# Attention heads in pairs on two halves of the TensorE array, and one turn of four PSUM banks

**Trace summary.** One profiled execution on the slowest core, in us unless ns is written; L12 is line 12 of the kernel. 1 busy time (PEld: TensorE's weight loads), 2 busy tenths in 40 slices (PEclk: granted clock), 3 DMA queues, 4 the chain that ended last, 5 costly groups with the idle time before them and its releaser, 6 DMA issues. The chain is left out here.

```text
span 867.1 us, 14306 instructions
## 1 busy us (share of the span) xinstructions
PE 758.3 (87%) x4309; PEld 487.7 (56%) x4310; DVE 568.5 (66%) x1374; ACT 409.4 (47%) x891; POOL 244.5 (28%) x327
## 2 busy tenths in 40 slices
PE   4679999999999999999999999992779998999930
PEld 3576565655655656566455555431469975666610
DVE  7755868788696877876778787302584455566646
ACT  3124464556555656666466666691423322222203
POOL 6325182331351033107100010102027413233323
PEclk9659999999998999999799999996689999999975
DMA  4754325140062006002500000002998323232345
GB/s 126 186 142 111 75 61 160 38 116 20 2 153 67 1 2 146 2 2 60 136 1 2 1 2 1 2 1 90 334 277 288 105 63 93 83 100 92 91 136 185
DMA packets 46667, 76.99 MB, mean 89 GB/s; under 512 B 5983, under 2 KB 27231, under 8 KB 45743
## 3 DMA queue, kind: packets, MB, share of 16 engines
q1 hardware_dynamic: 37455, 57.72, 24.7%
q0 software_dynamic: 5184, 14.72, 5.0%
q10 hardware_dynamic: 3968, 3.80, 1.3%
HBM read 42.40 MB, written 33.45 MB: 87 GB/s over the span
## 5 line engine op out<-in xcount | busy, mean ns | idle before, releaser
L543 ACT ACTIVATE probs<-scores 128x512 f32<-128x512 f32 (+3 forms) x609 | 291.4, 536 | 200.2 <-PE scores L675 182.9
L767 DVE TENSOR_REDUCE mx<-max_ps 128x1 f32<-128x512 f32 (+3 forms) x576 | 308.9, 594 | 79.3 <-PE max_ps L637 78.4
L637 PE MATMUL max_ps<-k_stack,q_stack 96*128 96x512 f32 (+3 forms) x832 | 258.4, 371 | 12.9 <-DVE mx L767 5.7
L675 PE MATMUL scores<-q_stack,k_stack 98*128 98x512 f32 (+3 forms) x609 | 235.0, 397 | 6.9 <-DMA q_stack<-m_rows 4.0
L637 PEld LDWEIGHTS max_ps<-k_stack,q_stack 96*128 96x128 f32 x832 | 151.4, 202 | 133.0 <-DVE mx L767 80.9
L695 PE MATMUL pv_ps<-probs,v_ones 128*17 128x512 f32 (+3 forms) x1280 | 152.6, 550 | 2.2 <-ACT probs L543 1.4
L675 PEld LDWEIGHTS scores<-q_stack,k_stack 98*128 98x128 f32 x609 | 118.3, 197 | 48.4 <-ACT probs L543 26.9
L450 POOL TENSOR_SCALAR_AFFINE_SELECT probs<-probs 128x512 f32<-128x512 f32 x64 | 40.6, 635 | 346.1 <-ACT probs L543 346.1
L1139 POOL DMA_INDIRECT token_y<-ys,dest x47 | 45.5, 968 | 103.1 <-DVE ys L1504 51.5
L1261 PE MATMUL gu_ps<-w_up_sb,xg_t 128*128 x188 | 68.2, 486 | 0.5 <-ACT xg_t L1198 0.3
L761 DVE TENSOR_REDUCE mx<-max_ps 128x4 f32<-128x512 f32 x64 | 44.3, 692 | 35.9 <-PE max_ps L642 34.4
(11 more groups left out here) (172 smaller groups left out, 758.9 us busy)
## 6 DMA issues: line engine op xcount, KB each, us to landing
kq_split<-kq_stage SPq DMA_DIRECT2D x96, 128.0 KB, 2.4
k_stack<-kq_split SPq DMA_DIRECT2D x8, 768.0 KB, 6.1
q_stack<-kq_split SPq DMA_DIRECT2D x32, 192.0 KB, 4.5
xg<-slot_x SPq DMA_DIRECT2D x47, 130.0 KB, 2.1
slot_x<-blank SPq DMA_DIRECT2D x11, 520.0 KB, 7.5
w_up_sb<-w_up SPq DMA_DIRECT2D x4, 1408.0 KB
w_dn_sb<-w_dn SPq DMA_DIRECT2D x4, 704.0 KB
x_raw<-xT SPq DMA_DIRECT2D x4, 512.0 KB, 5.8
```

The lines of the kernel that those rows point to most:

```text
L543: nc.scalar.activation(probs[:, s % 2, h, off:CH], score_bank(n)[:, off:CH], ACT.Exp)\
L637: ins = nc.tensor.matmul(max_ps[:, n % MAX_BANKS, at:at + keys], q_stack[0:STACK, u % 4, h, tile * P:(tile + 1) * P], k_stack[0:STACK, pai ...
L675: nc.tensor.matmul(score_bank(n)[:, off:CH], k_stack[:, 2 * g + h // 2, b * P:(b + 1) * P], q_stack[:, u % 4, h, off:CH], start=True, stop ...
L767: last = nc.vector.tensor_reduce(mx[:, u % 2, h * TPC + tile, column:column + 1], max_ps[:, n % MAX_BANKS, at:at + keys], AX.X, ALU.max)
```

**Old kernel.**

| what | us |
|---|---|
| time before, median of 3 runs (868.66 to 873.62) | 868.88 |
| the profiled execution's own time | 868.87 |
| its span | 867.1 |
| PE (TensorE matmul) busy | 758.3 (87%) |
| PEld (TensorE weight load) busy | 487.7 (56%) |
| DVE (VectorE) busy | 568.5 (66%) |
| ACT (ScalarE) busy | 409.4 (47%) |
| POOL (GpSimd) busy | 244.5 (28%) |

**Computes.**

```python
q = (x @ Wq).reshape(B, S, HEADS, HEAD_DIM).transpose(0, 2, 1, 3)
c_kv = x @ Wkv_down
k = (c_kv @ Wk_up).reshape(B, S, HEADS, HEAD_DIM).transpose(0, 2, 1, 3)
v = (c_kv @ Wv_up).reshape(B, S, HEADS, HEAD_DIM).transpose(0, 2, 1, 3)
...
qf = jnp.concatenate([q_nope, q_rope], axis=-1)
kf = jnp.concatenate([k_nope, k_rope], axis=-1)
scores = jnp.einsum('bhqd,bhkd->bhqk', qf, kf) * scale
scores = jnp.where(causal, -jnp.inf, scores)
weights = jax.nn.softmax(scores, axis=-1)
out = jnp.einsum('bhqk,bhkd->bhqd', weights, v)
```

**Patch.** The stack of each head is now its own: 48 rows and two rows for the maxima, on partitions 0 to 49 for an even head and 64 to 113 for an odd one. The zero blocks are gone. A score or maxima matmul covers the rows of one head, and those of an even and the odd head are issued one after the other, into two banks. `max_ps` and `aux_ps` (three banks and one) become `turn_ps` with four banks, which maxima, projections, transposes and outputs take in turn in TensorE's order, up to the last unit's first step; from there on the three first banks go to the scores and the fourth to what is left. The key stack is loaded, and the maxima rows are written, by twice as many DMAs.

```diff
-STACK = 2 * SPLIT
-ROWS = STACK + 2
+ROWS = SPLIT + 2
+HALF_ROWS = P // 2
...
-MAX_BANKS = 3
+TURN_BANKS = 4
+LAST_MAX_BANKS = TURN_BANKS - 1
...
+    turns += [m for m in max_at[-1] if last_bank_at[m[0]] >= 0]
+    for s in range(END):
+        if s == first_step[UNITS - 1]:
+            first_alone = len(turns)
+        for banks, jobs in zip(quarters(max_at[s], 2), quarters(aux_at[s], 2)):
+            turns += banks + jobs
...
+    for n, turn in enumerate(turns):
+        bank = n % TURN_BANKS if n < first_alone else LAST_MAX_BANKS
+        turn_bank[turn], turn_before[turn] = bank, user.get(bank)
+        user[bank] = turn
...
-        k_stack = sb("k_stack", [ROWS, HEADS // 2, S], F32R)
-        q_stack = sb("q_stack", [ROWS, 4, GH, CH], F32R)
+        k_stack = sb("k_stack", [P, HEADS // 2, S], F32R)
+        q_stack = sb("q_stack", [P, 4, GH // 2, CH], F32R)
...
-        max_ps = ps("max_ps", [P, MAX_BANKS, CH])
+        turn_ps = ps("turn_ps", [P, TURN_BANKS, CH])
         pv_ps = ps("pv_ps", [P, CH])
-        aux_ps = ps("aux_ps", [P, CH])
...
+            def bank_free(turn):
+
+                before = turn_before[turn]
+                if before in max_no:
+                    pe.wait_ge(max_done, max_no[before])
+                elif before:
+                    wait_read(pe, before)
+                return bank_of(turn)
...
-            def max_bank(bank):
+            def max_pair(bank):
...
+                two = (bank, (u, h + 1, i, kb))
                 for tile, k0, keys, at in parts:
...
+                    first = at == parts[0][3]
+                    for par in range(2):
+                        dst = bank_free(two[par]) if first else bank_of(two[par])
+                        ins = nc.tensor.matmul(dst[:, at:at + keys],
+                                               q_stack[half(par, SPLIT), u % 4, h // 2, tile * P:(tile + 1) * P],
+                                               k_stack[half(par, SPLIT), pair, kb * CH + k0:kb * CH + k0 + keys],
+                                               start=first, stop=not masked, skip_group_check=len(parts) > 1)
...
-                nc.tensor.matmul(score_bank(n)[:, off:CH], k_stack[:, 2 * g + h // 2, b * P:(b + 1) * P],
-                                 q_stack[:, u % 4, h, off:CH], start=True, stop=True).then_inc(pe_scores, 1)
+                nc.tensor.matmul(score_bank(n)[:, off:CH], k_stack[half(h % 2), 2 * g + h // 2, b * P:(b + 1) * P],
+                                 q_stack[half(h % 2), u % 4, h // 2, off:CH], start=True, stop=True).then_inc(pe_scores, 1)
...
-                banks, jobs = quarters(max_at[s]), quarters(aux_at[s], 2)
-                for half in range(2):
-                    for h in (2 * half, 2 * half + 1):
-                        run_banks(banks[h])
-                        if s < NS:
-                            score_head(s, h)
-                    for job in jobs[half]:
+                banks, jobs = quarters(max_at[s], 2), quarters(aux_at[s], 2)
+                for pair in range(2):
+                    run_banks(banks[pair])
+                    if s < NS:
+                        score_head(s, 2 * pair)
+                        score_head(s, 2 * pair + 1)
+                    for job in jobs[pair]:
                         run_aux(job)
```

More of the change, by code:

```diff
@@ L69, in max_banks @@
         c = u // UNITS_PER_CHUNK
-        return [(u, h, i, kb) for h in range(GH) for i in range(TPC) for kb in range(c)] + \
-               [(u, h, n, c) for h in range(GH) for n in range(len(SHARED_BANKS) + 1)]
+        return [(u, 2 * pair + par, i, kb) for pair in range(GH // 2) for i in range(TPC) for kb in range(c)
+                for par in range(2)] + \
+               [(u, 2 * pair + par, n, c) for pair in range(GH // 2) for n in range(len(SHARED_BANKS) + 1)
+                for par in range(2)]
     def bank_parts(bank):
@@ L162, in quarters, with half, mx_rows @@
         return [items[len(items) * k // n:len(items) * (k + 1) // n] for k in range(n)]
+    turns = []
+    for job in prologue:
+        if job[0] == "maxima":
+            turns += [m for m in max_at[-1] if m[0] == job[1]]
+        turns.append(job)
+    turns += [m for m in max_at[-1] if last_bank_at[m[0]] >= 0]
[4 more added lines that the diff above has]
+            turns += banks + jobs
+    assert all(turn in aux_no for turn in turns[first_alone:])
+    turn_bank, turn_before, user = {}, {}, {}
+    for n, turn in enumerate(turns):
+        bank = n % TURN_BANKS if n < first_alone else LAST_MAX_BANKS
+        turn_bank[turn], turn_before[turn] = bank, user.get(bank)
+        user[bank] = turn
+    last_shared = [[j for j in turns[:first_alone] if j in of][-1] for of in (by_act, by_dve)]
+    def half(par, rows=ROWS):
+        return slice(HALF_ROWS * par, HALF_ROWS * par + rows)
+    def mx_rows(h):
+        return ((h % 2) * (GH // 2) + h // 2) * TPC
     kq_dram = nc.dram_tensor("kq_split", (NCH, 4, 2, 3, DH * GH, CH), F32, kind="Internal").ap()
@@ L233, in build_attention @@
         dve_consts = sem("dve_consts")
-        zeros_low = sem("zeros_low")
-        zeros_high = sem("zeros_high")
+        ones_low = sem("ones_low")
         ones_ready = sem("ones_ready")
@@ L264, in score_bank, with bank_of @@
         def score_bank(n):
-            k = (n - LAST) % (SCORE_BANKS + MAX_BANKS)
+            k = (n - LAST) % (SCORE_BANKS + LAST_MAX_BANKS)
             if n < LAST or k < SCORE_BANKS:
                 return scores[:, (n if n < LAST else LAST + k) % SCORE_BANKS]
[L269 to L276, removed]
+            return turn_ps[:, k - SCORE_BANKS]
+        def bank_of(turn):
+            return turn_ps[:, turn_bank[turn]]
         def wait_read(eng, job):
@@ L323, in load_q @@
                     src = kq_dram[c, 2 * m + 1, par].rearrange("copy (d j) n -> (copy d) j n", j=GH)
-                    sp.dma_start(q_stack[par * SPLIT:(par + 1) * SPLIT, u % 4, par::2, :].bitcast(F32),
-                                 src[:, j0 // 2:j0 // 2 + 2, :]).then_inc(q_stacked, 16)
+                    sp.dma_start(q_stack[half(par, SPLIT), u % 4].bitcast(F32), src[:, j0 // 2:j0 // 2 + 2, :]).then_inc(q_stacked, 16)
             def load_chunk(c):
@@ L350, in store_piece @@
                     sp.wait_ge(kq_stored[0], 16 * 6 * (piece // 2 + 1))
+                    if piece == 1:
+                        sp.wait_ge(ones_low, 2)
                     if piece > 1:
-                        sp.wait_ge(k_stacked, 16 * (piece // 2))
-                    sp.dma_start(k_stack[0:STACK, 4 * m:4 * m + 4, c * CH:(c + 1) * CH].bitcast(F32),
-                                 kq_dram[c, n - 1].rearrange("two copy (d j) n -> (two copy d) j n", j=GH)).then_inc(k_stacked, 16)
+                        sp.wait_ge(k_stacked, 32 * (piece // 2))
+                    for two in range(2):
+                        sp.dma_start(k_stack[half(two, SPLIT), 4 * m:4 * m + 4, c * CH:(c + 1) * CH].bitcast(F32),
+                                     kq_dram[c, n - 1, two].rearrange("copy (d j) n -> (copy d) j n", j=GH)).then_inc(k_stacked, 16)
                     sp.wait_ge(kq_stored[1], 16 * 6 * (piece // 2 + 1))
@@ L397, in load_tokens @@
                     .then_inc(tok_loaded, 16)
-            nc.gpsimd.memset(q_stack[0:STACK, 0:2].bitcast(F32), 0.0).then_inc(zeros_low, 1)
-            link(nc.gpsimd.memset(k_stack[STACK:ROWS, :, 0:CH].bitcast(F32), 1.0))
+            for par in range(2):
+                nc.gpsimd.memset(k_stack[HALF_ROWS * par + 32:HALF_ROWS * (par + 1), :, 0:CH].bitcast(F32), 1.0)\
+                  .then_inc(ones_low, 1)
+            pool.wait_ge(ones_low, 2)
             link(nc.gpsimd.memset(ident[:], 0.0))
@@ L406, in _ @@
             for c in range(1, NCH):
-                pool.dma_start(k_stack[STACK:ROWS, :, c * CH:(c + 1) * CH].bitcast(F32),
-                               k_stack[STACK:ROWS, :, 0:CH].bitcast(F32)).then_inc(ones_ready, 16)
+                for par in range(2):
+                    ones = slice(HALF_ROWS * par + SPLIT, HALF_ROWS * par + ROWS)
+                    pool.dma_start(k_stack[ones, :, c * CH:(c + 1) * CH].bitcast(F32),
+                                   k_stack[ones, :, 0:CH].bitcast(F32)).then_inc(ones_ready, 16)
             link(nc.gpsimd.memset(mask_b[:], 0.0))
@@ L455, in _ @@
             pool.wait_ge(w_ready, 3)
-            pool.wait_ge(ones_ready, 16 * (NCH - 1))
+            pool.wait_ge(ones_ready, 32 * (NCH - 1))
             load_tokens(0)
@@ L490, in store_maxima @@
             def store_maxima(u):
-                wait_read(act, ("maxima", u))
+                act.wait_ge(dve_read, by_dve[("maxima", u)])
                 if u:
[L494 to L497, removed]
+                    act.wait_ge(m_stacked, 64 * u)
+                rows = GH * TPC // 2
+                for par in range(2):
+                    for part in range(2):
+                        at = HALF_ROWS * par + SPLIT + part
```

(62 more changed lines are left out.)

11 lines of the change are left out of this document (3 added, 8 removed).

**After the run.** The kernel now needs 7.8% more time.

The changed kernel takes 938.52 us (median of 10 runs, 926.17 to 953.46) against 867.97 us before (median of 10, 860.17 to 873.62): a ratio of 1.078, 95% interval 1.072 to 1.084. It is 8% slower. The ratio compares the runs within 1.5% of the fastest of each kernel, six and nine of the ten. Its profiled execution took 937.52 us, with a span of 935.8 us.

The account below looks back on a forecast made before the run. TensorE's in-order issue and three banks of maxima were taken to hold the pace in turn. TensorE's 93 to 128 us saving was capped at 93 us by VectorE; some 40 us expected: 868.9 - 40 = 829 us, range 798 to 872.

Parts of the forecast that it names:

- The sum: Attention loop, TensorE time: 55 us saved on score matmuls plus 38 to 73 us on maxima, estimated 93 to 128 us.
- the strongest way to a slower kernel: Attention: halves don't overlap, form switches and shared turns add waits; 0.1 us in 160 steps, 16 us, 885 us; slower 0.14.
- Ceiling and share of it: Stretch 110 to 520 us: VectorE's reductions unchanged, so 410 - 317 = 93 us at most; a bit under half expected, 40 us.
- The streaming term: Attention, TensorE: pairing halves the streaming time of 480 score matmuls, 480 x 0.23 / 2 = 55 us; maxima 38 to 73 us.
- Projections in the maxima's turn: Shared banks in attention: projections' readers now hold back maxima; a cost set against the gain, without its own size.
- The other feared costs: Attention: pairs need two free banks at once, weight loads stay as many, half-array and full-array forms switch; not sized one by one.

**Why the prediction was wrong.**

The forecast was 829 us (798 to 872), with a chance of 0.75 for faster; the measured time is 938.52 us, 8% slower. The main cause: with the scores and maxima as matmuls on half of the array (48 or 50 rows), TensorE's granted clock was at half for 256 us of the attention loop, against 25 us before. The loop grew from 522.4 to 593.3 us, and 54.3 of these 70.8 us lie in its first 48 steps, of which 167 of 234 us ran at half clock. With these matmuls put back on the full array (96 and 98 rows, with the zero blocks), and the order in pairs and the shared banks kept, the kernel took 877.68 us at a mean clock of 0.927, against 0.812 in the changed kernel. In 34 steps at full clock with that array form and at half clock in the changed kernel, 123.0 us stood against 171.4 us.

- **The clock (missed altogether; the step that failed).** The sum took every duration at full clock and left the clock where it was, 0.98 from 110 to 520 us. It fell to 0.78 there. All that TensorE does in such a stretch is then slower, also what the change doesn't touch: the eight value matmuls of a step take 1.91 us instead of 1.05 us. In 35 steps that ran wholly at half clock, and at full clock before, 120.6 us became 176.6 us. At this loss for each us at half clock (0.32 us), the 231.2 us more of it in the loop come to 73 us, an estimate near the 70.8 us lost.
- **The halves do overlap (right).** The prediction named as the strongest way to a slower kernel that they would not, so that each half matmul still holds back the next by 0.23 us; that is not how it became slower. In the changed kernel two of them together hold it back by 0.23 us. The Trainium skill, "TensorE: Matmul & The Clock Gate", Part 3, has matmuls on distinct row groups start some 4 ns apart and run at once; the trace agrees, with two 512-column matmuls in 0.40 us.
- **Ceiling and share of it (mis-sized).** The prediction took 93 us, the idle time of VectorE, as the most to gain, and a bit under half of it, 40 us, as the gain. Where both kernels run at full clock, 90 steps went from 273.0 to 270.0 us, 1%; these steps' share of the 40 us would be 21 us (40 x 273.0 / 522.4, an estimate). Part was given back by the order and the shared turn: with the full array but both of these kept, the kernel was 1.5% slower than before (interval 0.5 to 2.5%) at about the same clock (0.927 and 0.922). Against that kernel the halves gained 7.3 us in 90 steps at full clock in both (279.0 to 271.7 us). The streaming term was too large as well: its 55 us took all 480 score matmuls at 512 columns, while from 120 to 480 us 305 of 417 had 512. In one step at full clock TensorE issues three of four scores and then waits for ScalarE to free a score bank (0.21 us of idle time) before the last score and the value matmuls; from 110 to 520 us the idle time before the scores that ScalarE ended grew from 1.4 to 15.6 us. That these three score banks set the new limit is read from the trace and wasn't tested.
- **Projections in the maxima's turn (feared, not found as a main cost).** That the readers of projections would hold back maxima in the four shared banks was named as a cost. With the halves kept and the banks parted again, three for maxima and one for the rest, the kernel was slower still: 963.07 us, 1.110 times the kernel before. The other feared costs, switches between half-array and full-array matmuls among them, were not measured one by one.
- **Why the clock falls.** Idle time isn't needed for it. With both matmuls of each pair put on the same half of the array (a kernel that leaves out the odd heads' own scores), so that the two don't overlap, TensorE was busy 6.80 of 6.80 us, the clock then fell from full to half and stayed there for 75 us, and the kernel took 1121.83 us at a mean clock of 0.692. With 96 and 98 rows (half of them zeros in the queries), pair order and shared turn, the clock of 310 to 520 us was 1.00 with TensorE busy for 204 of 210 us. The number of rows that a matmul covers goes along with the clock; whether it is the rows themselves or the half-array form, no run here tells apart. Nor is idle time ruled out as a second cause in the changed kernel: before its long fall of 61 us TensorE had been busy 6.46 of 6.80 us, but before a later one only 4.22 of 7.00 us. The kernel before fell too after idle time, 4 times in its loop, but for 10.2 us at most; the changed one fell 15 times, for up to 61.4 us, in which TensorE was busy for 56.0 us. The Trainium skill, "TensorE: Matmul & The Clock Gate", Part 1, has the clock set by how busy TensorE has been. Taken as the busy time of the profile, this rule would have kept the stream on one half, which shows no gap, at full speed; here the measurement decides, and busy time isn't enough.
- **Giving the clock back, by steps and not by the whole.** A full-array matmul as filler in front of each bank of maxima brought the clock back to 0.99 (110 to 520 us), but cost more than it gave: 951.38 us in one run. In 35 steps that went from half clock to full by it the time fell from 177.6 to 145.1 us with work only added; in 91 steps at full clock with and without it the time rose from 274.8 to 318.1 us. One filler for each pair in the first 48 steps alone made those steps 17 us shorter than the change had them (one trace of each), and left the whole at 930.42 us, 1.076 times the kernel before. So no run shows the halves at full clock without added work; that the clock costs the time rests on the run without the halves and on the comparison of equal steps.

**What to carry to other kernels.**

Zero rows in a stack need not be waste: here the clock stayed nearly full (0.98 from 110 to 520 us) with matmuls on 96 to 98 rows, half of them zeros in the queries, and not with 48 to 50 (0.78). Before splitting a full-array stream into half-array pairs, count what the engine would lose at half clock; look at the granted clock of the first profile before any wait, and compare equal pieces of work at equal clock. A shorter busy time on TensorE can be worth little on a path that a second engine shares (1% in the steps at full clock here); read from one step which wait would end last after the cut.

**What the runs showed of the hardware.**

- The clock fell to half while TensorE had no idle time: busy 6.80 us of 6.80 us before the fall and 75.1 us of 75.1 us behind it, on matmuls of 48 and 50 rows that didn't overlap, with value matmuls of 128 rows between them. The mean clock was 0.692 with no overlap, 0.812 with overlap, and 0.927 with 96 and 98 rows.
- More work of the same kind raised it partly (every half-array matmul twice: 0.884), full-array filler fully (0.931, against 0.922 before).
- At half clock a stretch can last although TensorE stays busy: 61.4 us with 56.0 us busy in the changed kernel, against at most 10.2 us in the loop before.
- Zeros in half of the rows of the queries didn't bring it down: 0.98 from 110 to 520 us in the kernel before.
- Two matmuls of 512 columns on the two halves hold the next back by 0.23 us, two on the same half by 0.47 us, both at full clock.
